# A deformable-convolution, attention and experts kernel: transposed source tiles, grouped x distances, all weights on VectorE, picks from the logits

**Trace summary.** One profiled execution on the slowest core, in us unless ns is written; L12 is line 12 of the kernel. 1 busy time (PEld: TensorE's weight loads), 2 busy tenths in 40 slices (PEclk: granted clock), 3 DMA queues, 4 the chain that ended last, 5 costly groups with the idle time before them and its releaser, 6 DMA issues.

```text
span 763.5 us, 32568 instructions
## 1 busy us (share of the span) xinstructions
PE 646.1 (85%) x14954; PEld 478.2 (63%) x14954; DVE 466.8 (61%) x560; ACT 368.8 (48%) x568; POOL 294.4 (39%) x287
## 2 busy tenths in 40 slices
PE   6479889898886798999898569899999999996546
PEld 1156667676641566666677558688888888874333
DVE  0587857767615867868763433567666666675554
ACT  0265545556422655466552143466566656654612
POOL 4054644646510555545542051343434343420400
PEclk9856878979998569799888655899999999999769
DMA  8310000000003100000000360000000000000002
GB/s 297 79 26 3 5 3 5 4 3 4 4 6 66 32 4 4 3 4 4 5 3 5 80 176 1 1 2 0 0 0 0 0 0 0 0 2 1 0 2 111
DMA packets 6407, 18.06 MB, mean 24 GB/s; under 512 B 1869, under 2 KB 4237, under 8 KB 5573
## 3 DMA queue, kind: packets, MB, share of 16 engines
q1 hardware_dynamic: 6286, 16.24, 7.6%
HBM read 12.37 MB, written 3.87 MB: 21 GB/s over the span
## 4 chain that ended last, share of the span: by engine, by line
PE 76%; DVE 7%; issue 5%; ACT 5%; DMA 3%; POOL 1%; SPq 1%; DVEq 0%; POOLq 0%; ACTq 0%
PE banks L268 21%; PE banks L199 10%; PE banks L844 9%; PE banks L821 5%; PE banks L888 5%; PE banks L869 5%; PE banks L903 4%; PE banks L171 3%; PE banks L185 2%; PE banks L615 2%; ACT y L301 2%; DMA off<-in_places_dram 2%; PE banks L834 1%; PE banks L229 1%; DVE norm_stats L757 1%
## 5 line engine op out<-in xcount | busy, mean ns | idle before, releaser
L322 POOL TENSOR_TENSOR y<-hy,hx 128x576 f32<-128x576 f32 (+1 forms) x104 | 167.4, 1631 | 211.3 <-DVE hy L396 209.3
L268 PE MATMUL banks<-y,xt 32*64 32x144 f32 (+1 forms) x6656 | 172.8, 316 | 22.6 <-issue 11.8
L268 PEld LDWEIGHTS banks<-y,xt 32*64 32x64 f32 x6656 | 117.7, 150 | 54.6 <-issue 35.6
L322 DVE TENSOR_TENSOR y<-hy,hx 128x576 f32<-128x576 f32 (+1 forms) x104 | 121.7, 1214 | 5.0 <-DVE hy L396 0.5
L1085 POOL TENSOR_TENSOR y<-y,stats 128x1024 f32<-128x1024 f32 x32 | 60.9, 1902 | 109.1 <-DVE stats L1017 109.0
L349 ACT ACTIVATE hx<-banks 128x768 f32<-128x768 f32 x96 | 62.1, 651 | 66.2 <-PE banks L171 65.1
L301 DVE COPY y<-banks 128x768 f32<-128x768 f32 x48 | 45.9, 955 | 76.9 <-PE banks L268 76.9
L354 ACT ACTIVATE hy<-banks 128x768 f32<-128x768 f32 (+1 forms) x92 | 71.7, 805 | 36.7 <-PE banks L185 36.3
L199 PE MATMUL banks<-y,w_dc 64*64 64x128 f32 x2304 | 85.9, 304 | 3.5 <-issue 2.4
L199 PEld LDWEIGHTS banks<-y,w_dc 64*64 64x64 f32 x2304 | 76.4, 153 | 10.7 <-issue 9.0
L1007 DVE TENSOR_REDUCE stats<-banks 128x16 f32<-128x1024 f32 x32 | 39.2, 1225 | 69.7 <-PE banks L844 69.7
(11 more groups left out here) (141 smaller groups left out, 823.0 us busy)
## 6 DMA issues: line engine op xcount, KB each, us to landing
src<-in_x_dram SPq DMA_DIRECT2D x4, 578.0 KB, 5.8
y<-in_w_dram SPq DMA_DIRECT2D x1, 2080.0 KB
xt<-in_xt_dram SPq DMA_DIRECT2D x1, 2048.0 KB, 11.3
off<-in_w_dram SPq DMA_DIRECT2D x2, 1024.0 KB
out_dram<-tokens SPq DMA_DIRECT2D x4, 512.0 KB, 2.7
offsets_dram<-tokens SPq DMA_DIRECT2D x32, 54.0 KB
off<-offsets_dram SPq DMA_DIRECT2D x16, 108.0 KB
w_dc<-in_w_dc_dram SPq DMA_DIRECT2D x2, 288.0 KB, 9.3
```

The costliest lines, as they stand in the source:

```text
L268: last = nc.tensor.matmul(ap(out, [[UNIT_ROWS * PITCH - 2, 3], [PITCH, strip.n], [1, WIN_COLS]]), m.xt[32 * j:32 * j + 32, strip.tile_row, ...
L322: multiply(dst, hy, hx, ALU.mult).then_inc(cv.s_ready[g], 1)
```

**Timings so far.**

| | before |
|---|---|
| median of 3 runs | 763.32 us (757.2 to 764.7) |
| profiled execution, its own time | 765.27 us |
| its span | 763.5 us |
| mean granted TensorE clock | 0.851 |
| TensorE matmul busy | 646.1 us (85%) |
| VectorE busy | 466.8 us (61%) |
| ScalarE busy | 368.8 us (48%) |
| GpSimd busy | 294.4 us (39%) |
| TensorE's share of the chain that ended last | 76% |
| TensorE's waits from 43 to 213 us, the six largest | "issue" 7.0, 1.1; ScalarE 6.2, 2.0, 0.4; GpSimd's product 1.3 |
| two VectorE copies out of PSUM, one unit apart | at 136.12 and 144.06 us, 0.96 us each |
| the clips behind the second (L393, L396) | 0.75 and 1.00 us |
| VectorE's passes for the picks (L1235, L1241, L1244, L1246, L1250) | 1.23, 1.23, 1.21, 1.23, 0.75 us |

**Computes.**

```python
off1 = conv2d(x, w_off1, b_off1, stride=1, pad=1)
out = relu(bn_inf(deform_conv(x, off1, w_dc1, 1, 2, 2), g1, beta1, m1, v1))
off2 = conv2d(out, w_off2, b_off2, stride=1, pad=1)
out = relu(bn_inf(deform_conv(out, off2, w_dc2, 1, 2, 2), g2, beta2, m2, v2) + x)
# deform_conv: each of 9 taps reads the image bilinearly at
# its place + offset; then an einsum over channels and taps
t = tokens(out)
t = t + attention(layernorm(t))          # 8 heads, 32 keys
t = t + experts(layernorm(t))
# experts(x):
logits = einsum("bsd,ed->bse", x, gate_w) + gate_b
probs = softmax(logits, axis=1)          # over the 1024 tokens
vals, idx = top_k(probs of each expert, 8)
pooled = einsum("bked,bke->bed", x[idx], vals)
out = gelu(pooled @ w1) @ w2
outputs[idx] += out * vals
```

**Patch.**

- `turn_pe`: one 128x128 transposition for each of the four column tiles, in place of sixteen products of 32 columns with the identity; `stage` is laid out for it.
- `columns_pe`: all three kernel columns in one product of 144 places; an item is half of the column tiles, in place of two and then one kernel column for all tiles. ScalarE takes two items of 576 in place of 768 and 384.
- VectorE makes the weights of both groups; GpSimd makes none.
- Experts: the eight largest logits are replaced by -3e38 in a copy (`rest`), both are exponentiated by ScalarE, and their difference is the picks; they are not divided by the sum, which is done on the small pooled rows and on the answers. Both groups' logits come first.

```diff
@@ columns_pe
-    kx, n = (0, 2) if part == 0 else (2, 1)
-    for c in range(TC):
+    places = UNIT_ROWS * WIN_COLS
+    for c in (2 * part, 2 * part + 1):
         for g in range(2):
             rows = group_rows(g, 1)
-            at = offset_at(row, 3 * ky + kx, 0) + TILE_COLS * c - 2 * kx
+            at = offset_at(row, 3 * ky, 0) + TILE_COLS * c
             last = nc.tensor.matmul(
-                ap(m.ps[:, bank + g, c * UNIT_ROWS * WIN_COLS:], [[X_HATS // 3, n], [WIN_COLS, UNIT_ROWS], [1, WIN_COLS]]),
-                m.sel[rows, c, :], ap(m.off_flat[rows, at:], [[HALF_PIX - 2, n], [W, UNIT_ROWS], [1, WIN_COLS]]),
+                ap(m.ps[:, bank + g, c % 2 * places:], [[2 * places, 3], [WIN_COLS, UNIT_ROWS], [1, WIN_COLS]]),
+                m.sel[rows, c, :], ap(m.off_flat[rows, at:], [[HALF_PIX - 2, 3], [W, UNIT_ROWS], [1, WIN_COLS]]),
                 start=True, stop=True, skip_group_check=True)
@@ turn_pe
     for c in range(TC):
-        for j in range(PAIRS):
-            last = nc.tensor.matmul(m.ps[32 * j:32 * j + 32, bank, c * P:(c + 1) * P], m.stage[:, tile_row % 2, j, c, :],
-                                    m.identity[:, :], start=True, stop=True, skip_group_check=True)
+        last = nc.tensor.transpose(m.ps[:, bank, c * P:(c + 1) * P],
+                                   m.stage[:, tile_row % 2, c, :, :].rearrange("p i n -> p (i n)"), m.identity[:, :])
@@ sampler_act
-            first, end = (0, 2 * X_HATS // 3) if item[2] == 0 else (2 * X_HATS // 3, X_HATS)
-            nc.scalar.activation(m.hx[:, u % 2, :, first:end], m.ps[:, bank:bank + 2, 0:end - first], ACT.Abs
-                                 ).then_inc(cv.emptied, 1)
+            n = X_HATS // 6
+            nc.scalar.activation(ap(m.hx[:, u % 2, 0, n * item[2]:], [[X_HATS, 2], [2 * n, 3], [1, n]]),
+                                 ap(m.ps[:, bank, :], [[BANK, 2], [n, 3], [1, n]]), ACT.Abs).then_inc(cv.emptied, 1)
@@ sampler_pool
     for unit in cv.plan.units:
-        for strip in unit.strips:
-            weigh(nc.gpsimd.tensor_tensor, pool, m, cv, unit, strip, 1)
         if cv.k == 0 and unit.row >= 2 and unit.ky == 0:
             stage(unit.row - 2)
@@ sampler_dve
         for strip in unit.strips:
-            weigh(nc.vector.tensor_tensor, dve, m, cv, unit, strip, 0)
+            for g in range(2):
+                weigh(nc.vector.tensor_tensor, dve, m, cv, unit, strip, g)
@@ experts_act
     def exponentials(g):
         act.wait_ge(ex.gate_max, g + 1)
+        act.wait_ge(ex.left_out, g + 1)
         nc.scalar.activation(ex.pick[:, g, :], ex.pick[:, g, :], ACT.Exp, bias=ex.neg_max[:, g:g + 1],
                              accum_out=ex.gate_sum[:, g:g + 1]).then_inc(ex.gate_exp, 1)
+        nc.scalar.activation(ex.rest[:, g, :], ex.rest[:, g, :], ACT.Exp, bias=ex.neg_max[:, g:g + 1]
+                             ).then_inc(ex.gate_exp, 1)
 
     norm_act(nc, act, m, ex.ln, {PAIRS: lambda: logits(0)})
+    logits(1)
     exponentials(0)
-    logits(1)
     exponentials(1)
@@ experts_dve
-        nc.vector.max(ex.top[:, g, 0, :], ex.pick[:, g, :]).then_inc(ex.top_steps, 1)
...
-        dve.wait_ge(ex.gate_exp, g + 1)
-        nc.vector.max(ex.top[:, g, 1, :], ex.pick[:, g, :]).then_inc(ex.pick_steps, 1)
-        nc.vector.reciprocal(ex.gate_rsum[:, g:g + 1], ex.gate_sum[:, g:g + 1]).then_inc(ex.rsum_ready, 1)
...
-        nc.vector.match_replace(ex.rest[:, g, :], ex.top[:, g, 1, :], ex.pick[:, g, :], 0.0).then_inc(ex.pick_steps, 1)
...
-        nc.vector.tensor_tensor(ex.rest[:, g, :], ex.pick[:, g, :], ex.rest[:, g, :], ALU.subtract
-                                ).then_inc(ex.pick_steps, 1)
...
-        nc.vector.tensor_scalar(ex.pick[:, g, :], ex.rest[:, g, :], ex.gate_rsum[:, g:g + 1], None, ALU.mult
+        nc.vector.max(ex.top[:, g, :], ex.pick[:, g, :]).then_inc(ex.top_ready, 1)
...
+        nc.vector.match_replace(ex.rest[:, g, :], ex.top[:, g, :], ex.pick[:, g, :], LEFT_OUT).then_inc(ex.left_out, 1)
+
+    def picks(g):
+        dve.wait_ge(ex.gate_exp, 2 * g + 2)
+        nc.vector.tensor_tensor(ex.pick[:, g, :], ex.pick[:, g, :], ex.rest[:, g, :], ALU.subtract
                                 ).then_inc(ex.picked, 1)
+
+    leave_out(0)
+    leave_out(1)
+    picks(0)
+    picks(1)
+    nc.vector.reciprocal(ex.gate_rsum[:, :], ex.gate_sum[:, :]).then_inc(ex.rsum_ready, 1)
     dve.wait_ge(ex.pooled_in_psum, 1)
-    nc.vector.tensor_copy(ex.pooled_rows, m.ps[:, POOLED, 0:GROUPS * C]).then_inc(ex.pooled_copied, 1)
+    dve.wait_ge(ex.rsum_ready, 1)
+    over_channels = ex.gate_rsum[:, :].unsqueeze(2).to_broadcast([P, GROUPS, C])
+    nc.vector.tensor_tensor(ex.pooled_rows.rearrange("p (g c) -> p g c", g=GROUPS),
+                            m.ps[:, POOLED, 0:GROUPS * C].rearrange("p (g c) -> p g c", g=GROUPS), over_channels,
+                            ALU.mult).then_inc(ex.pooled_copied, 1)
...
+    dve.wait_ge(ex.answer_whole, 1)
+    nc.vector.tensor_tensor(ex.answers[:, :, :], ex.answers[:, :, :], over_channels, ALU.mult
+                            ).then_inc(ex.answer_sb, 1)
```

More of the change, by code:

```diff
@@ L220, in stage_pool @@
     for pr in range(PAIRS):
-        last = nc.gpsimd.tensor_copy(m.stage[:, tile_row % 2, pr, :, :].rearrange("p a (r c) -> p a r c", c=TILE_COLS),
+        last = nc.gpsimd.tensor_copy(m.stage[:, tile_row % 2, :, pr, :].rearrange("p a (r c) -> p a r c", c=TILE_COLS),
                                      image_rows(m.convs[1].src, pr, tile_row).rearrange("p r (a c) -> p a r c", c=TILE_COLS))
@@ L1097 @@
 EXPERTS, TOPK, HID = 32, 8, 256
+LEFT_OUT = -3.0e38
 GROUPS = NIMG * EXPERTS // P
@@ L1232, in experts_dve, with leave_out @@
     norm_dve(nc, dve, m, ex.ln)
-    for g in range(GROUPS):
+    def leave_out(g):
         dve.wait_ge(ex.logits_ready, 2 * g + 2)
-        nc.vector.max(ex.top[:, g, 0, :], ex.pick[:, g, :]).then_inc(ex.top_steps, 1)
-        dve.wait_ge(ex.top_steps, g + 1)
-        nc.vector.tensor_scalar(ex.neg_max[:, g:g + 1], ex.top[:, g, 0, 0:1], -1.0, None, ALU.mult
+        nc.vector.max(ex.top[:, g, :], ex.pick[:, g, :]).then_inc(ex.top_ready, 1)
+        dve.wait_ge(ex.top_ready, g + 1)
+        nc.vector.tensor_scalar(ex.neg_max[:, g:g + 1], ex.top[:, g, 0:1], -1.0, None, ALU.mult
@@ L1238, in experts_dve @@
                                 ).then_inc(ex.gate_max, 1)
-        dve.wait_ge(ex.gate_exp, g + 1)
-        nc.vector.max(ex.top[:, g, 1, :], ex.pick[:, g, :]).then_inc(ex.pick_steps, 1)
-        nc.vector.reciprocal(ex.gate_rsum[:, g:g + 1], ex.gate_sum[:, g:g + 1]).then_inc(ex.rsum_ready, 1)
-        dve.wait_ge(ex.pick_steps, 3 * g + 1)
-        nc.vector.match_replace(ex.rest[:, g, :], ex.top[:, g, 1, :], ex.pick[:, g, :], 0.0).then_inc(ex.pick_steps, 1)
-        dve.wait_ge(ex.pick_steps, 3 * g + 2)
@@ L1246, in experts_dve @@
-        nc.vector.tensor_tensor(ex.rest[:, g, :], ex.pick[:, g, :], ex.rest[:, g, :], ALU.subtract
-                                ).then_inc(ex.pick_steps, 1)
-        dve.wait_ge(ex.pick_steps, 3 * g + 3)
-        dve.wait_ge(ex.rsum_ready, g + 1)
-        nc.vector.tensor_scalar(ex.pick[:, g, :], ex.rest[:, g, :], ex.gate_rsum[:, g:g + 1], None, ALU.mult
-                                ).then_inc(ex.picked, 1)
-    dve.wait_ge(ex.pooled_in_psum, 1)
-    nc.vector.tensor_copy(ex.pooled_rows, m.ps[:, POOLED, 0:GROUPS * C]).then_inc(ex.pooled_copied, 1)
+        nc.vector.match_replace(ex.rest[:, g, :], ex.top[:, g, :], ex.pick[:, g, :], LEFT_OUT).then_inc(ex.left_out, 1)
@@ L1269, in experts_dve @@
     nc.vector.tensor_tensor(ex.answers[:, :, :], m.ps[:, ANSWERS, 0:GROUPS * C].rearrange("p (g c) -> p g c", g=GROUPS),
-                            ex.w2_bias.unsqueeze(1).to_broadcast([P, GROUPS, C]), ALU.add).then_inc(ex.answer_sb, 1)
+                            ex.w2_bias.unsqueeze(1).to_broadcast([P, GROUPS, C]), ALU.add
+                            ).then_inc(ex.answer_whole, 1)
+    dve.wait_ge(ex.answer_whole, 1)
+    nc.vector.tensor_tensor(ex.answers[:, :, :], ex.answers[:, :, :], over_channels, ALU.mult
+                            ).then_inc(ex.answer_sb, 1)
     for pr in range(PAIRS):
@@ L1311, in program @@
         m.stage = s_buffer[:, 2 * ALL_SLOTS * BANK:2 * ALL_SLOTS * BANK + 2 * PAIRS * P].rearrange(
-            "p (s i c n) -> p s i c n", s=2, i=PAIRS, c=TC)
+            "p (s c i n) -> p s c i n", s=2, i=PAIRS, c=TC)
         m.s_all = s_buffer[:, 0:ALL_SLOTS * 2 * BANK].rearrange("p (s g n) -> p s g n", s=ALL_SLOTS, g=2)
@@ L1495, in program @@
         ex.answers = y_all[:, 8448:8576].rearrange("p (g n) -> p g n", g=GROUPS)
-        ex.top = sb("top", [P, GROUPS, 2, TOPK])
+        ex.top = sb("top", [P, GROUPS, TOPK])
         ex.neg_max = sb("neg_max", [P, GROUPS])
@@ L1517, in program @@
         ex.gate_exp = sem("ex_gate_exp")
-        ex.top_steps = sem("ex_top_steps")
-        ex.pick_steps = sem("ex_pick_steps")
+        ex.top_ready = sem("ex_top_ready")
+        ex.left_out = sem("ex_left_out")
```

(1 more changed line is left out.)

**Estimate beforehand.** TensorE was taken to bound both convolutions, so only shortening its own work or waits pays. The sum 2 + 4 + 3 + 6 - 0.3, called about 14 us, all on the path, gave 750 us, range 741 to 761.

**After the run.** The kernel now needs 4.1% less time.

| | before | after |
|---|---|---|
| median | 763.0 us (10 runs, 754.28 to 771.24) | 738.57 us (10 runs, 722.39 to 747.98) |
| ratio | | 0.9585, interval 0.9499 to 0.967 |
| profiled execution, its own time | 765.27 us | 741.26 us |
| its span | 763.5 us | 739.4 us |
| TensorE matmul busy | 646.1 us | 633.6 us |

The kernel became faster: by 3.2% in the medians, by 4.1% in the ratio. The executions of the kernel after scatter by 3.5%, in step with the granted clock (a span of 720.5 us at a clock of 0.888, of 746.1 us at 0.848).

What follows compares the result with a forecast made beforehand.

Steps and rivals of the forecast that it cites:

- The four gains: Savings predicted across convolutions and experts: weights about 2 us, turns 4 us, x distances 3 us, experts' gate 6 us.
- the one small loss: In the experts' tail, one small product more was to give back 0.3 us.
- The x distances: TensorE, both convolutions: eight matmuls of 144 columns for sixteen save about 0.06 us a unit, 3 us in 48 units.
- The turn: TensorE's turning of tile rows: four real transpositions take about 0.55 us against 1.08, 0.5 us saved eight times, 4 us.
- The weights: At each convolution's start, moving GpSimd's half to VectorE removes some 0.4 us and a wait up to 1.3: about 2 us.
- The mechanism forecast for VectorE: Sampling weights: without GpSimd in its way, VectorE's 576-element product takes 0.76 us, not 1.327; busy 5.75 of 7.94 us.
- The strongest way to the other side: Sampling: access pattern causes the 1.327 us; VectorE needs 7.8 us per two-strip unit, kernel near 778 us; slower by >1%: 0.10.
- The gate: Experts: with both groups' logits first, group 1's picks reach TensorE at 729.5 us instead of 735.60, 6 us sooner.
- the overlap of the exponentials with VectorE's passes: Experts: exponentials run beside VectorE's six passes of 1.23 us, with short waits between; part of the 6 us.

**Why the prediction was wrong.**

**The direction was right, the size was not.** The forecast was 750 us, in a range that began at 741; the kernel went from 763.0 to 738.57 us, by 24 us. The four gains and the one small loss of its sum make 14.7 us, which it called about 14, and 750 us is only 13 below its start. That slip is small beside the rest: of the four gains two were far too small and two too large.

**The x distances, predicted at 3 us, bring 12 to 16: this is the main cause of the result, and the step that failed.** The distances of a unit (a band of four output rows and one kernel row) are formed by eight products of 144 columns in place of sixteen of 96 and 48. The prediction priced that by the durations of the products, 0.06 us in each of 48 units, and no row showed what a product of 144 would take. The saving by durations is even less, 0.50 us becoming 0.48. The sum had no term for the clock, and it is there that the time went. What changed with the number of products is how long TensorE kept its full clock.

- With the new turn, kernels with sixteen products a unit took 748.5 to 754.3 us and those with eight 734.2 to 738.6; with the old turn about 761 and 746.0 to 750.3. Who makes the weights and which gate it is made no visible difference. With everything of the change but sixteen products in the new even items the kernel took 753.5 us. With eight products in uneven items of three and one column tiles it took 735.5 us, so the even items of ScalarE are not it.
- In the traces the two convolutions held the low one of the clock's two levels (1.2 in place of 2.4 GHz) for 101 to 120 us with sixteen products and for 71 to 97 us with eight. TensorE's busy time at the low clock fell from 107.8 to 80.2 us on average. Half of the difference, 13.8 us, is what the fuller clock gives back, of the 18.9 us by which the two convolutions became shorter; 3.5 are less waiting and 1.5 less work. Half is an approximation: the same sampling products take 1.20 us at the low clock and 0.68 at the full one.

That the number of products is the cause is shown by kernels that differ in it and share the rest. The size is uncertain by 3 to 4 us: a fit to all executions gives 14.2 us, and one to those that the ratios use gives 11.5, there hardly more than the turn's 10.5. That it acts through the clock is read from one trace of each kernel and agrees in size. Why fewer products go with more time at the full clock was not isolated.

What came before each fall of the clock is on record. In the kernel after it fell four times between 60 and 205 us, where TensorE's longest wait is 1.3 us: at 62.1, 99.7, 140.6 and 164.5 us, 1.0 to 2.8 us after the start of a wait of 0.76 us (the first) or 1.25 us (the others). All 94 falls in the convolutions of the eleven traces came shortly after a wait of 0.6 us or more (a size chosen for the count), where without a connection about one in four would. More than half of such waits brought no fall, and kernels with sixteen products had as many of them as those with eight but more falls (8 to 13 against 6 to 9). So waits take part, and they alone do not explain the difference. The clock was also low already when each convolution began, after the wait for its offsets. The Trainium skill ("TensorE: Matmul & The Clock Gate", What's actually happening) says that the low clock is the default and that activity lifts it. The starts of the convolutions agree with that; the falls inside them came in stretches where TensorE was nearly always busy.

Eight products of 48 columns take 0.20 us at the full clock, 25 ns each. The same page of the Trainium skill (Wait — 56ns, not 53.3ns?) puts a floor of about 25 ns between the starts of small matmuls; the trace agrees, and it fits the 0.02 us a unit: eight starts at 37.5 ns for 96 columns and eight at 25 ns for 48, against eight at 60 ns for 144.

**The turn, predicted at 4 us, brings 9 to 12.** For the second convolution the tile rows of the first are turned on TensorE, now by real transpositions instead of narrow products with the identity. That was sized nearly rightly for one turn: 1.01 us became 0.58, for eight turns 3.4 us at the full clock, and about twice that at the low one, where it is 1.86 and 1.05 us. With the turn as the only change the kernel took 754.3 us where before took 761.6; with the old turn alone put back into the kernel after 746.0 us. TensorE's work in the convolutions (its busy time, that at the low clock counted half) fell from 257.2 to 249.5 us on average, 7.7 us; at the mean clock of about 0.86 that is an estimated 9 us. Only 3.6 us of it are in the turns' own instructions. Most of the rest is in the sampling products, which did not change, and was not explained. The last turn gains nothing, as it waits for GpSimd's staging: 0.88 us before, 1.29 after. With eight products the traces also show the turn's gain partly given back: the time at the low clock rose from 71 and 72 us to 77 to 97, and the two convolutions became only 2.7 us shorter on average. One trace of each kernel doesn't settle whether that is more than scatter.

**The weights, predicted at 2 us, bring nothing that can be measured** (-1.0 +- 5.8 us in the one fit, -3.9 +- 3.9 in the other; with the old split put back the kernel took 736.8 us). The change lets VectorE make the weights of both groups of images, where GpSimd had made half. The mechanism forecast for VectorE was right: the product of 576 elements fell from 1.3 to 0.753 us once GpSimd no longer multiplied beside it (with the old split put back it took 1.291 us again), and VectorE's busy time stayed the same, 466.8 and 466.1 us. The strongest way to the other side, that the long duration belongs to the access pattern, is refuted; its VectorE time for a unit of two strips was given as 7.8 us and comes to 8.0 from its own terms. The Trainium skill ("SBUF — State Buffer", Who interferes with whom) says that a VectorE instruction with two SBUF inputs contends with a GpSimd instruction that reads SBUF; by that rule, the trace agrees.

**The gate, predicted at 6 us, brings 4 in its own stretch and none that can be told in the total** (-0.3 +- 5.8 and -2.9 +- 3.9 us in the two fits; with the old gate put back the kernel took 735.8 us). In the experts the picks are now formed from the logits, and both groups' logits come first. From the first gate product to the transpositions of group 1's picks 18.6 us became 15.3, not the forecast 12.5. The step that failed here is the overlap of the exponentials with VectorE's passes: ScalarE got two more exponentials of 1024 elements, and all four and a table load of 1.28 us line up behind the second group's logits. The last of them ends at 709.43 us, with only one subtraction of VectorE behind it. The tail after the pooling scatters by 4 us with the clock (8.9 or 5.6 us for the same expert products), which hides a gain of this size.

**What to carry to other kernels.**

Where TensorE sets the pace and its granted clock is below 1, the durations of its instructions at one clock do not price a change of their number: look at how long the stage holds the low clock, and change the count of small products alone to find out. Here forming the same columns by half as many products paid 12 to 16 us where the durations said 1 to 3. Look also for TensorE's short waits shortly before the clock falls: every fall inside these two stages had one. The instructions of an engine that TensorE hardly waits for can become 40% shorter without a gain that can be measured.

**What the hardware showed that was not expected.**

- The time at the low clock differs by up to 50 us between kernels whose TensorE work in the stage differs by under 3% (71 us with 257.0 us of work, 120 us with 250.4). With old turns and eight products it was the shortest (72 and 71 us) though their work was the largest, so less work does not by itself mean less time at the low clock.
- All 94 falls of the clock in the convolutions of the eleven traces came shortly after a wait of TensorE of 0.6 us or more, some after only 0.76 us, though most such waits brought no fall.
- GpSimd's staging copy of 128x128 elements has a median of 306 ns where GpSimd makes half of the weights, and of 831 ns where VectorE makes them all, with either layout of the stage. GpSimd then does nothing but these copies, and they fall beside VectorE's products; that this is the reason was not tested.
